# Weight strips loaded in one transfer into two neighbouring ring slots, and the mean pieces dealt out anew

## What was changed

A strip is two pieces, k and k + 1 with k even. Where both pieces of a wq or wo strip, or of a strip of w1 or w2 for the means, follow within five places of each other, one transfer of 1 MB (8 KB per partition) brings both into two neighbouring slots, an even one and the next. It waits until both slots are free, and signals one semaphore, that of the first slot; both consumers wait on that. The consumers still work on the halves, 128 x 1024 each. The slot taken is the one (or pair) whose last use is oldest. wqk and wo are laid out in DRAM so that the two halves of a strip lie side by side; w1 and w2 did already. wv and wk remain in single pieces.

The mean pieces are dealt out anew, as pieces per stage (the number of pieces of all kinds in brackets):

| stage | before | after |
|---|---|---|
| units 0 to 21 | 31 (39) | 41 (49) |
| units 22 to 43 | 49 (57) | 53 (61) |
| units 44 to 67 | 48 (64) | 34 (50) |
| units 68 to 79 | 6 (30) | 2 (26) |
| tiles b | 42 | 46 |

```diff
@@ -108,21 +108,19 @@
             elif r >= 68:
                 put(("u", r), "A", "wo", 2 * (r - 68))
                 put(("u", r), "A", "wo", 2 * (r - 68) + 1)
-                if r % 2:
-                    gamma(("u", r), "D")
-            elif r >= LAG and r % 2:
-                gamma(("u", r), "ADA" if r % 4 == 1 else "AAA")
-            elif r in (1, 4, 7, 10, 19):
-                gamma(("u", r), "A")
-            elif r >= LAG and r % 4 == 0:
-                gamma(("u", r), "AA")
-            else:
+                if r == 73:
+                    gamma(("u", r), "DD")
+            elif r < LAG:
+                gamma(("u", r), "A" if r == 1 else "ADA" if r % 3 == 2 else "AD")
+            elif r < 44:
+                gamma(("u", r), "ADA" if r % 2 else "AAA" if r % 4 == 0 else "AD")
+            elif r % 4 != 2 or r == 50:
                 gamma(("u", r), "AD")
         for n in range(4):
             put(("t", n), "A", "wo", 24 + 2 * n)
             put(("t", n), "A", "wo", 25 + 2 * n)
         for i in range(NT):
-            gamma(("b", i), "ADAA" if 4 <= i < 10 else "ADA")
+            gamma(("b", i), "ADAA" if i else "AD")
         assert next(gam, None) is None
 
     def of(self, place, eng):
@@ -139,24 +137,40 @@
 
     def __init__(self):
         place = {n: p for p, ns in PC.at.items() for n in ns}
-        self.slot, self.use, self.prev = [], [], []
-        seen, last, turn = [0] * 8, [None] * 8, [0, 0]
+
+        def wide(n):
+            kind, k = place[n]
+            return kind == "u" and k < 44
+
+        def joined(n):
+            kind, k = place[n]
+            return kind != "x"
+
+        def partner(n):
+            _, kind, k = PC.rows[n]
+            if kind in ("wv", "wk"):
+                return None
+            m = next((m for m in range(n + 1, min(n + 6, NPC)) if PC.rows[m][1:] == (kind, k + 1)), None)
+            return m if k % 2 == 0 and m is not None and joined(n) and joined(m) else None
+
+        self.slot, self.sem, self.use = [None] * NPC, [None] * NPC, [None] * NPC
+        self.prev, self.pair = [None] * NPC, [None] * NPC
+        seen, last = [0] * 8, [None] * 8
         for n in range(NPC):
-            kind, k = place[n]
-            wide = 1 if kind == "u" and k < 44 else 0
-            m = 8 if wide else 4
-            sl = turn[wide] % m
-            if not wide:
-                sl = min(range(4), key=lambda c: -1 if last[c] is None else last[c])
-            if wide and last[4] is None:
-                sl = 4
-                turn[1] = 4
-            turn[wide] += 1
+            if self.slot[n] is not None:
+                continue
+            m = partner(n)
+            both = [n] if m is None else [n, m]
+            free = range(8) if wide(n) and wide(both[-1]) else range(4)
+            starts = [c for c in free if len(both) == 1 or c % 2 == 0]
+            age = lambda c: max(-1 if last[c + d] is None else last[c + d] for d in range(len(both)))
+            sl = min(starts, key=lambda c: (age(c), c))
             seen[sl] += 1
-            self.slot.append(sl)
-            self.use.append(seen[sl])
-            self.prev.append(last[sl])
-            last[sl] = n
+            self.prev[n] = [last[sl + d] for d in range(len(both))]
+            self.pair[n] = len(both)
+            for d, p in enumerate(both):
+                self.slot[p], self.sem[p], self.use[p] = sl + d, sl, seen[sl]
+                last[sl + d] = p
         self.extra = {e: max(PC.cnt[n][e] for n in range(NPC) if self.slot[n] >= 4) for e in "AD"}
 
 
...
@@ -279,6 +293,7 @@
         kf_all = b16(KF, 4 * S).rearrange("p (g t) -> p g t", t=S)
         v_all = b16(VT, NT * 512).rearrange("p (i o) -> p i o", o=512)
         ring = [f32((RING if n < 4 else Q0 + 16384) + 4096 * n, 1024) for n in range(8)]
+        ring2 = {n: f32((RING if n < 4 else Q0 + 16384) + 4096 * n, 2048) for n in range(0, 8, 2)}
         xb = [f32(16384 + 8192 * n, 2048) for n in range(4)]
         wvb = b16(Q0, 8192)
         xnb = [b16(WB + 4096 * n, 2048) for n in range(2)]
@@ -412,25 +427,28 @@
         def _(sp):
             def load_piece(n):
                 _, kind, k = PC.rows[n]
+                c, sl = RG.pair[n], RG.slot[n]
+                if c is None:
+                    return
+                w = slice(1024 * (k % 2), 1024 * (k % 2) + 1024 * c)
                 if kind == "wv":
                     src = wv[k]
                 elif kind == "wk":
-                    src = wqk[k // 2, k % 2]
+                    src = wqk[k // 2, :, w]
                 elif kind == "wq":
-                    src = wqk[4 + k // 2, k % 2]
+                    src = wqk[4 + k // 2, :, w]
                 elif kind == "wo":
-                    src = wo[k // 2, k % 2]
+                    src = wo[k // 2, :, w]
                 else:
-                    w = w1s if k < 88 else w2s
-                    src = w[(k % 88) // 2, :, 1024 * (k % 2):1024 * (k % 2) + 1024]
-                m, sl = RG.prev[n], RG.slot[n]
-                if m is None and sl >= 4:
-                    sp.wait_ge(a_xn, 16)
-                elif m is not None and PC.rows[m][0] == "A":
-                    sp.wait_ge(r_act, PC.cnt[m]["A"])
-                elif m is not None:
-                    sp.wait_ge(r_dve, PC.cnt[m]["D"])
-                sp.dma_start(out=ring[sl], in_=src).then_inc(r_ld[sl], 16)
+                    src = (w1s if k < 88 else w2s)[(k % 88) // 2, :, w]
+                for m in RG.prev[n]:
+                    if m is None and sl >= 4:
+                        sp.wait_ge(a_xn, 16)
+                    elif m is not None and PC.rows[m][0] == "A":
+                        sp.wait_ge(r_act, PC.cnt[m]["A"])
+                    elif m is not None:
+                        sp.wait_ge(r_dve, PC.cnt[m]["D"])
+                sp.dma_start(out=ring2[sl] if c == 2 else ring[sl], in_=src).then_inc(r_ld[sl], 16)
 
             def load_pieces(place):
                 for n in PC.at.get(place, []):
@@ -949,7 +967,7 @@
             def use_pieces(place, n0=0, n1=None):
                 for n in PC.of(place, "A")[n0:n1]:
                     _, kind, k = PC.rows[n]
-                    act.wait_ge(r_ld[RG.slot[n]], 16 * RG.use[n])
+                    act.wait_ge(r_ld[RG.sem[n]], 16 * RG.use[n])
                     src = ring[RG.slot[n]]
                     if kind == "gam":
                         act.activation(src, src, AF.Abs, accum_out=gcol[:, k:k + 1]).then_inc(r_act, 1)
...
```

More of the change, by code:

```diff
@@ L224, in build_nc @@
     x0 = ext("x0", [S, D])
-    wqk = ext("wqk", [20, 2, 128, 1024])
+    wqk = ext("wqk", [20, 128, 2048])
     wv = ext("wv", [8, 128, 1024])
-    wo = ext("wo", [16, 2, 128, 1024])
+    wo = ext("wo", [16, 128, 2048])
     w1s = ext("w1s", [NHC, 128, 2048])
@@ L1245, in use_pieces @@
                     k = PC.rows[n][2]
-                    dve.wait_ge(r_ld[RG.slot[n]], 16 * RG.use[n])
+                    dve.wait_ge(r_ld[RG.sem[n]], 16 * RG.use[n])
                     dve.reduce_sum(gcol[:, k:k + 1], ring[RG.slot[n]], axis=AXL.X,
@@ L1758, in _host_pack @@
     wqk = np.ascontiguousarray(
-        wqkT.reshape(20, 128, 2, 8, 128).transpose(0, 2, 4, 3, 1)).reshape(20, 2, 128, 1024)
+        wqkT.reshape(20, 128, 16, 128).transpose(0, 3, 2, 1)).reshape(20, 128, 2048)
     wvp = np.ascontiguousarray(
         f(Wv).reshape(512, 8, 2, 128).transpose(1, 3, 2, 0)).reshape(8, 128, 1024)
-    wop = np.ascontiguousarray(f(Wo).reshape(2, 1024, 16, 128).transpose(2, 0, 3, 1))
+    wop = np.ascontiguousarray(f(Wo).reshape(2048, 16, 128).transpose(1, 2, 0))
     w1p = np.ascontiguousarray(
```

## The computation

```python
def attn(x):                       # x: 2048 x 2048 per core
    q, k, v = x @ Wq.T, x @ Wk.T, x @ Wv.T      # 16 heads of q, 4 of k and v
    qf, kf = elu(rope(q)) + 1, elu(rope(k)) + 1
    # running sums over the tokens: state += k v^T, z += k; out = q state / (q z)
    return out @ Wo.T

def quantize(w):
    gamma = mean(abs(w))
    return clip(round(w / (gamma + 1e-8)), -1, 1)

def ffn(x):
    hidden = sigmoid(x @ quantize(w1).T) * (x @ quantize(w2).T)
    return hidden @ quantize(w3).T

x = x + layernorm(attn(layernorm(x)))
x = x + layernorm(ffn(layernorm(x)))
```

## Baseline

| what | value |
|---|---|
| runs of the kernel before | 2383.82, 2569.52, 2689.79 us |
| profiled execution, its own time | 2383.75 us |
| its span (slowest core; all: 2373.3 to 2382.2) | 2382.2 us |
| busy: TensorE / VectorE / ScalarE | 2296.7 / 1582.4 / 1223.5 us |
| moved by DMA | 526.53 MB, mean 221 GB/s |
| packets; of these under 8 KB | 95546; 59536 |
| granted TensorE clock | 0.992 to 0.994 on all cores |

### Profiler output for the unedited kernel

How to read it: one execution, slowest core, us unless ns; L and a number is a source line. 1 busy time by engine, 2 the same in 40 slices (tenths; PEclk the granted TensorE clock), 3 DMA queues, 4 the chain that set the end, 5 groups by cost and what they waited for, 6 DMA issues and landing times.

```text
span 2382.2 us, 33928 instructions; the slowest of 8 cores (2373.3 to 2382.2 us)
## 1 busy us (share of the span) xinstructions
PE 2296.7 (96%) x11044; PEld 1048.0 (44%) x11044; DVE 1582.4 (66%) x2043; ACT 1223.5 (51%) x1569; POOL 123.2 (5%) x166
## 2 busy tenths in 40 slices
PE   5999999989998999999999999999999999999997
PEld 2444444434444444444444444444444444444443
DVE  5678987867677677777658888888884333235544
ACT  4647777766656555555556766666663000011222
POOL 1000000000000000000001110110110000000000
PEclk8999999999999999999999999999999999999999
DMA  8899899878864466676546666666665533366764
GB/s 260 261 267 260 254 261 264 257 237 268 286 208 148 174 239 241 235 251 225 191 150 223 217 235 214 235 235 212 234 206 198 184 133 133 121 218 236 265 238 168
DMA packets 95546, 526.53 MB, mean 221 GB/s; under 512 B 10576, under 2 KB 10704, under 8 KB 59536
## 3 DMA queue, kind: packets, MB, share of 16 engines
q1 hardware_dynamic: 71728, 405.60, 52.0%
q0 software_dynamic: 23648, 118.76, 14.5%
HBM read 439.12 MB, written 85.20 MB: 220 GB/s over the span
## 4 chain that ended last, share of the span: by engine, by line
PE 72%; DVE 8%; issue 7%; ACT 6%; DMA 5%; DVEq 0%; ACTq 0%; POOLq 0%; SPq 0%
PE psa L795 24%; PE psa L902 16%; PE psb L795 9%; PE psa L649 8%; PE psb L902 6%; PE psa L734 4%; DMA arena<-w2s 3%; PE psb L734 2%; DVE arena L1251 2%; DMA arena<-x 1%; ACT arena L1094 1%; PE psa L631 1%; DVE arena L1423 1%; DVE arena L1356 1%; DMA arena<-wv 1%
## 5 line engine op out<-in xcount | busy, mean ns | idle before, releaser
L795 PE MATMUL psa<-arena 128*128 128x512 f16 x3520 | 791.4, 380 | 21.7 <-ACT arena L1112 11.7
L795 PEld LDWEIGHTS psa<-arena 128*128 128x128 f16 x3520 | 341.3, 98 | 449.4 <-issue 50.9
L902 PE MATMUL psa<-arena 128*128 128x512 fp8e4 x1760 | 385.2, 379 | 0.7 <-ACT arena L1219 0.7
L795 PE MATMUL psb<-arena 128*128 128x512 f16 x1408 | 325.7, 379 | 0.0
L649 PE MATMUL psa<-arena 128*128 128x512 bf16 x1280 | 309.4, 379 | 2.1 <-DVE arena L1298 2.1
L902 PEld LDWEIGHTS psa<-arena 128*128 128x128 f16 x1760 | 172.2, 98 | 208.6 <-issue 1.3
L795 PEld LDWEIGHTS psb<-arena 128*128 128x128 f16 x1408 | 137.7, 98 | 165.7 <-issue 0.2
L649 PEld LDWEIGHTS psa<-arena 128*128 128x128 bf16 x1280 | 122.1, 98 | 140.4 <-issue 6.0
L1086 ACT ACTIVATE arena<-arena 128x2048 f16<-128x2048 f32 x86 | 171.8, 1998 | 1.0 <-DMA arena<-w1s 1.0
L1094 ACT ACTIVATE arena<-arena 128x2048 f16<-128x2048 f32 x86 | 171.7, 1996 | 0.0
L1125 ACT ACTIVATE arena<-arena 128x512 f32<-128x512 f32 x88 | 55.0, 625 | 213.6 <-DVE arena L1488 213.1
(11 more groups left out here) (145 smaller groups left out, 2512.3 us busy)
## 6 DMA issues: line engine op xcount, KB each, us to landing
arena<-w3s SPq DMA_DIRECT2D x88, 1024.0 KB, 6.0
arena<-w1s SPq DMA_DIRECT2D x90, 512.0 KB, 7.5
arena<-w2s SPq DMA_DIRECT2D x90, 512.0 KB, 6.2
arena<-w1s SPq DMA_DIRECT2D x43, 1024.0 KB, 6.7
arena<-w2s SPq DMA_DIRECT2D x43, 1024.0 KB, 6.4
arena<-hids SPq DMA_DIRECT2D x13, 2816.0 KB, 12.0
arena<-x POOLq DMA_DIRECT2D x32, 1024.0 KB, 8.8
hids<-arena POOLq DMA_DIRECT2D x44, 512.0 KB, 7.6
```

The lines of the kernel that those rows point to most:

```text
L795: mm = pe.matmul(bank(dst), w[:, 128 * d:128 * d + 128], x(d), start=(first and d == 0), stop=(d == 7), skip_group_check=True)
L902: mm = pe.matmul(bank(dst), w, cb[sl][:, k], start=(first and k == 0), stop=(k == KP - 1), skip_group_check=True)
```

## Forecast, written ahead of the run

The prediction took the four-slot weight ring to bound the projection stage behind unit 45, with about 16 us hanging on it. From 2383.8 us, -11 for quicker turns and +4 for stalls gave 2377 us, range 2362 to 2394.

## On the chip

Change in run time: +0.37%.

The changed kernel takes 2396.14 us against 2386.47 us before (medians of 6 runs each); the ratio is 1.0037, with a 95% interval of 1.0025 to 1.0049. It is slower, by about 9 us.

The account below looks back on a forecast made before the run.

Parts of the forecast that it names:

- The four-slot ring bounds the units behind 44, about 16 us hang on it: Units 45 to 80: slots turn over too slowly, costing 10.8 us up to unit 61 and some 5 more to 80.
- 50 pieces in 24 units, a turn every 9.3 us for two pairs, of which landing and use take about 9; two thirds of the 16 us come back, -11: Units 44 to 67: cutting 64 pieces to 50 slows the needed slot turn from 7.3 to 9.3 us, gaining 11 us.
- Some stalls appear there and where a mean pair holds its slots across two wq units: +4: Early units given more pieces, and wq units sharing a held mean pair: stalls costing 4 us together.
- The early units take ten more pieces and 22 to 43 four more; 1 MB transfers are fast enough for it: Units 0 to 43: 14 pieces go ahead; in units 0 to 21, 49 pieces at 330 GB/s take 78 of 81 us.
- The DMA share of 0.91 at 261 GB/s: Early units before the change: DMA engines already 0.91 busy at 261 GB/s, where the 14 pieces are added.
- The way to slower that was given: Units 0 to 21 at 282 GB/s need 10 us more, stalls cost 4, pairs give back only 8: about 2390 us.
- its bad case: The strongest way to slower: joined transfers at most 282 GB/s, +10, stalls +4, pairs only -8, about 2390 us.
- the stalls of the sum: The +4 us for stalls in early units and where a mean pair spans two wq units, kept at 4 in the slower case.

## Looking back

### Why the prediction was wrong

The prediction was a small gain, 2377 us in a range of 2362 to 2394; measured were 2396.14 us, a ratio of 1.0037, outside the range and on the other side.

**The main cause.** From unit 44 on the ring has four slots, so with joined transfers two pairs. In each of two bursts (units 45 to 48 and 56 to 59) four wq strips are needed in four units, and between them lie two pairs of mean pieces whose halves are consumed in two successive units. Such a mean pair held one pair of slots, and all wq strips went through the other, one after the other: cast 2.0 us, transfer 4.8 to 4.9 us, 7.0 to 7.1 us a strip, where a unit lasts 4.86 us. The four units took 26.2 and 26.1 us instead of 21.6 and 22.7 before (mean of the cores). Two changes, each alone, took that loss away. With the same deal of the pieces, but transfers joined only up to unit 43, the four units took 22.0 and 22.8 us and the kernel 0.9978 (0.9967 to 0.9989) of the time before. With the transfers joined as in the changed kernel, but the eight mean pieces of the bursts consumed elsewhere, they took 19.7 and 19.7 us and the kernel 0.9953 (0.9936 to 0.9970). So it is the joined transfers of the four-slot ring together with mean pieces between the wq strips.

How much of it is the holding over two units was measured too. With those pieces left in the bursts, but each pair consumed within one unit, the four units took 21.3 and 24.1 us; part of the first gain only moved to the four units behind (22.9 us against 21.6), while behind the second burst more was gained (19.8 against 21.8). Over a burst and the four units behind it, the changed kernel loses 8.5 us against the kernel without mean pieces in the bursts, at each of the two; the holding makes 3.5 us of it at the first and 3.9 us at the second. The rest is tied to mean pieces in the bursts, by the slots given out the turn of a pair from one unit to the next; that was not tested by itself.

**"The four-slot ring bounds the units behind 44, about 16 us hang on it": right, a little large.** Without mean pieces in the bursts units 21 to 77 took 274.2 us against 283.1 before, on the mean of the cores, so 8.9 us were there to be had; on core 0, of which the 16 us were read, 12.9 us (units 45 to 77: 158.4 us against 171.3 us).

**"50 pieces in 24 units, a turn every 9.3 us for two pairs, of which landing and use take about 9; two thirds of the 16 us come back, -11": this step failed.** It set a mean rate against a time that each strip must keep. In a burst the demand is one strip a unit plus a mean pair every second unit, and a held pair leaves one pair for the strips. With the -11 and the +4 below, 7 us less were expected there; units 45 to 77 took 175.6 us against 166.9 before, 8.7 us more. The landing was even overestimated, 4.8 to 4.9 us in the burst instead of about 7, and the step failed all the same. What helped was the smaller count of pieces: with the new deal alone and no transfer joined these units took 164.4 us and the kernel 0.9969 (0.9948 to 0.9989) of the time before. Joining alone, with the old deal, cost 1.71% (1.49 to 1.93%), about 41 us. So the step credited the pairs with a gain that came from the deal alone.

**"Some stalls appear there and where a mean pair holds its slots across two wq units: +4": a mechanism that was there, mis-sized.** It had been named. In the early units, the "there" of the sentence, no stall appeared. Behind unit 45 the changed kernel loses 17 us against the one without mean pieces in the bursts, about four times the term: 6.5 us in the first burst and 2.0 us behind it, 6.4 us in the second and 2.1 us behind it. Of these, about 7.5 us are the holding that was named. Units 73 to 77 took 22.0 us against 20.3 before, and 21.5 us even without mean pieces in the bursts; with the same deal and no transfer joined there it was 20.4 and 21.1 us. What makes this difference was not tested.

**"The early units take ten more pieces and 22 to 43 four more; 1 MB transfers are fast enough for it": right.** From the start of unit 0 to the transposes of unit 21 it took 78.6 us in both kernels, and from there to unit 45 116.1 us in both. Joined transfers moved 344 GB/s while their queue was busy against 296 before. In the first 22 units they were needed: the same pieces in transfers of 512 KB took 80.8 us there on the mean of the cores, with a DMA share of 0.98 at 302 GB/s from 115 to 195 us. From unit 21 to 45 they were hardly needed, 116.4 us. The DMA share of 0.91 at 261 GB/s had been read as nearly the limit; it was the demand of that kernel.

**The way to slower that was given** (joined transfers no faster than 282 GB/s, early units 10 us longer, about 2390 us) did not happen either: between the start of unit 0 and unit 77 the loss lies entirely behind unit 45. That unit 0 began 2.7 us later in the one profiled execution of the changed kernel (111.3 against 108.6 us) was in no term, and its cause is open. The range was too narrow on the slow side, because its bad case left the bursts at the stalls of the sum.

A page's rule would have pointed the same wrong way. The Trainium skill, page "DMA: Bandwidth & Descriptors", section "Measured (HBM→SBUF, 128 partitions, SWDGE, issued from GpSimd)", advises batching transfers to at least 1 MiB. The trace agrees on the direction of the rate, 344 GB/s while busy against 296, here for transfers that SyncE issues. The time does not follow: joined alone, the kernel took 1.0171 of the time before, since behind unit 45 the rate was not what bound it.

The window from the transposes of unit 45 to those of unit 49 shows that at a glance. In 25.1 us TensorE was busy 20.5, VectorE 17.0 and ScalarE 16.2 us, at a DMA share of 0.57: none of them is full. In the kernel before the same four units took 21.9 us on this core, with TensorE busy 20.4 us and a DMA share of 0.90.

### What to carry to other kernels

Joining two loads halves the number of independent turns of a ring, and a slot pair is free only when its last half is consumed. So before joining, walk the slots through the densest units, not through the mean of the stage: note for each load which consumption releases it, and compare transfer plus use with the distance to its own use. Where two consumers share a joined load, let them consume it in the same unit, and keep loads that can wait out of the units where urgent ones come one after the other. Judge a new deal of work and a new form of transfer apart: here the deal gained 0.3% alone, joining lost 1.7% alone, and with eight pieces moved the two together gained 0.5%, with an interval that overlaps that of the deal alone. A form can also pay in one stage and cost in the next: joined transfers kept the first 22 units at 78.6 us where single ones needed 80.8, and with eight slots there they cost nothing.

### What the runs showed of the hardware

- A DMA share of 0.9 was not a ceiling of the rate: from 115 to 195 us the kernel before, with 512 KB transfers, had 268 GB/s at a share of 0.92, and the same kernel with more of them asked for had 302 GB/s at 0.98. At 0.98 the pieces did come late: TensorE was busy 78.4 of the 80 us instead of all of them.
- In a stretch with little other traffic a 1 MB strip landed in 4.8 to 4.9 us, while 512 KB strips took a median of 6.1 us in the crowded queue of the kernel before (300 to 400 us). Here the larger transfer, in lighter traffic, was the faster to land; size and traffic were not varied apart.
- The start of the units differs between the eight profiled executions, but the pace behind it hardly does. Unit 0 began at 108.6 and 109.2 us on the mean of the cores in the two kernels with the old DRAM layout and single transfers, and at 111.3 to 113.8 us in the six executions with the new layout and joined transfers. From there to the transposes of unit 21 every core of seven executions took 78.6 us. Single cores of one execution start up to 9 us apart, so with one profile a kernel these few microseconds are not put down to a part of the change.
